# Cells of a software-pipelined transformer kernel set further apart, twin buffers for the experts, and row-maximum products over the whole quarter

## The diff under test

The cells get other times. The mixer's cells lie over 0.76 of a unit instead of 0.70, with empty places after the inverse roots and other steps; the scan's statistics and normalization are cut into more cells. VectorE's splitting of q and k (and of an expert tile's tokens) into a rounded part and a rest becomes a cell of its own, behind the ScalarE copy that it reads. The routing cells (g_...) lie further apart. The row-maximum products are spread over 0.06 to 1 of the quarter instead of 0.16 to 1. The product with the values of a step comes after both halves of the next step's scores; the last one of a quarter falls into the next quarter's gelu stretch, and the copy of its result (keep) is a cell of its own. In the last batch the tiles follow one another singly, 0.1 of a unit apart. The transposed tile, the expert output and the gathered expert rows have two buffers each, with semaphores to match.

```diff
-    first, span = n - 1.25, 0.70
+    first, span = n - 1.25, 0.76
-    names = [("r_stats",), ("r_newton",), ("r_normal",), ("r_turn",), ("r_q",), ("r_k",), ("r_v",), ("r_kt",),
+    names = [("r_stats",), ("r_newton",), None, ("r_normal",), None, ("r_turn",), ("r_q",), ("r_k",), ("r_v",), ("r_kt",),
...
 def when_front(n):
-    out = [(n - 0.48, ("f_stats", n)), (n - 0.46, ("f_newton", n)), (n - 0.44, ("f_normal", n, 0)),
-           (n - 0.43, ("f_normal", n, 1)), (n - 0.40, ("f_turn", n)), (n - 0.37, ("f_q", n)), (n - 0.345, ("f_k", n)),
-           (n - 0.32, ("f_v", n))]
+    out = [(n - 0.475, ("f_stats", n)), (n - 0.455, ("f_newton", n)), (n - 0.42, ("f_normal", n, 0)),
+           (n - 0.41, ("f_normal", n, 1)), (n - 0.39, ("f_turn", n)), (n - 0.365, ("f_q", n)), (n - 0.345, ("f_k", n)),
+           (n - 0.34, ("f_split_q", n)), (n - 0.315, ("f_v", n)), (n - 0.305, ("f_split_k", n))]
     for t in range(NG):
         at = n + (t - 1) / 4
         out.append((at - 0.012, ("f_spread", n, t)))
         for i in range(2 * TT):
-            out.append((at + (BURST + (1 - BURST) * i / (2 * TT)) / 4 + 0.0001, ("max", n, t, i // 2, 1 - i % 2)))
+            out.append((at + (0.06 + 0.94 * i / (2 * TT)) / 4 + 0.0001, ("max", n, t, i // 2, 1 - i % 2)))
     return out
...
             out.append((here, ("s", n, step, 0)))
-            if step:
-                out.append((here + 0.005, ("pv", n, step - 1)))
             out.append((here + (1 - BURST) / TT / 8, ("s", n, step, 1)))
-            if kt == 1 and t:
-                out.append((here + 0.03, ("turn_out", n, t - 1)))
-    return out + [(n + 1.004, ("pv", n, STEPS - 1)), (n + 1.018, ("turn_out", n, NG - 1)), (n + 1.034, ("ctx", n)),
-                  (n + 1.05, ("proj", n))]
+            if kt:
+                out.append((here + (1 - BURST) / TT / 8 + 0.005, ("pv", n, step - 1)))
+            elif t:
+                out += [(at + 0.02, ("pv", n, step - 1)), (here + 0.005, ("keep", n, t - 1)),
+                        (here + 0.035, ("turn_out", n, t - 1))]
+    return out + [(n + 1.01, ("pv", n, STEPS - 1)), (n + 1.022, ("keep", n, NG - 1)),
+                  (n + 1.034, ("turn_out", n, NG - 1)), (n + 1.05, ("ctx", n)), (n + 1.068, ("proj", n))]
 
 
 def when_routing(r):
-    names = (("g_stats", 0.065), ("g_newton", 0.08), ("g_normal", 0.095), ("g_turn", 0.12), ("g_logits", 0.145),
-             ("g_pick", 0.165), ("g_weigh", 0.185))
+    names = (("g_stats", 0.085), ("g_newton", 0.105), ("g_normal", 0.14), ("g_turn", 0.17), ("g_logits", 0.195),
+             ("g_pick", 0.215), ("g_weigh", 0.245))
...
     b = 2 * m + 1
-    out = [(b + 1.215, ("k_rank", m))]
-    out += [(b + 1.25 + 0.0115 * i, ("scatter", m, i)) for i in range(4 * TT)]
+    out = [(b + 1.27, ("k_rank", m))]
+    out += [(b + 1.305 + 0.0115 * i, ("scatter", m, i)) for i in range(4 * TT)]
     for s in range(TILES):
+        if m == RUNS // 2 - 1:
+            at = burst(m, 0) + 0.1 * s
+            out += [(at - 0.25, ("w_load", m, s)), (at - 0.16, ("x_load", m, s)), (at - 0.09, ("x_turn", m, s)),
+                    (at - 0.085, ("x_split", m, s)), (at, ("hid", m, s, 0)), (at + 0.02, ("hid", m, s, 1)),
+                    (at + 0.13, ("out", m, s, 0)), (at + 0.14, ("out", m, s, 1)), (at + 0.145, ("y_store", m, s))]
+            continue
         at, odd = burst(m, s // 2), s % 2
         out.append((at - (0.1 if odd else 0.23), ("w_load", m, s)))
         out.append((at - 0.14 + 0.01 * odd, ("x_load", m, s)))
         out.append((at - 0.08 + 0.03 * odd, ("x_turn", m, s)))
+        out.append((at - 0.05 + 0.03 * odd, ("x_split", m, s)))
...
-        tT_s = sb("tT_s", [P, TILE])
+        tT_s = sb("tT_s", [P, 2, TILE])
...
-        y_sb = sb("y_sb", [P, HALVES * C])
-        y_g = sb("y_g", [P, 2, TT, C])
+        y_sb = sb("y_sb", [P, 2, HALVES * C])
+        y_g = sb("y_g", [P, 2, 2, TT, C])
...
-                if h == 0 and tile:
-                    act.wait_ge(y_out, 16 * tile)
-                act.copy(y_sb[:, C * h:C * (h + 1)], src).then_inc(act_freed, 1)
+                if h == 0 and tile >= 2:
+                    act.wait_ge(y_out[tile % 2], 16 * (tile // 2))
+                act.copy(y_sb[:, tile % 2, C * h:C * (h + 1)], src).then_inc(act_freed, 1)
...
                 if tile >= W_SLOTS:
-                    before = tile - W_SLOTS
-                    pool.wait_ge(act_filled, act_ring.count("out", before // TILES, before % TILES, 1))
+                    pool.wait_ge(y_kept, tile - W_SLOTS + 1)
```

More of the change, by code:

```diff
@@ L149, in when_retention @@
              ("r_spread", 3), ("r_pair", 6), ("r_sum", 2), ("r_pair", 7), ("r_sum", 3),
-             ("r_gn", 0), ("r_gn", 1), ("r_gn", 2), ("r_gn", 3), ("r_out",)]
-    return [(first + span * i / len(names), (name[0], n, *name[1:])) for i, name in enumerate(names)]
+             ("r_gn", 0), None, ("r_gn", 1), ("r_gn", 2), None, ("r_gn", 3), None, ("r_out",)]
+    return [(first + span * i / len(names), (name[0], n, *name[1:])) for i, name in enumerate(names) if name]
 def when_scan(n):
[L155 to L159, removed]
+    first, span = n - 1.25, 0.76
+    names = [("r_stats",), ("r_newton",), None, ("r_normal",), None, ("r_turn",), ("s_gate",), ("s_recip",), ("s_psi",),
+             ("s_rot", 0), ("s_rot", 1), ("s_scan", 0), None, ("s_scan", 1), ("s_back", 0), ("s_back", 1), ("s_phi",),
+             ("s_turn", 0), None, ("s_turn", 1), ("s_stats", 0), ("s_stats", 1), ("s_newton",), None, ("s_scale",),
+             ("s_norm", 0), ("s_norm", 1), ("s_norm", 2), ("s_norm", 3), ("s_out",)]
+    return [(first + span * i / len(names), (name[0], n, *name[1:])) for i, name in enumerate(names) if name]
 def when_front(n):
-    out = [(n - 0.48, ("f_stats", n)), (n - 0.46, ("f_newton", n)), (n - 0.44, ("f_normal", n, 0)),
-           (n - 0.43, ("f_normal", n, 1)), (n - 0.40, ("f_turn", n)), (n - 0.37, ("f_q", n)), (n - 0.345, ("f_k", n)),
-           (n - 0.32, ("f_v", n))]
+    out = [(n - 0.475, ("f_stats", n)), (n - 0.455, ("f_newton", n)), (n - 0.42, ("f_normal", n, 0)),
+           (n - 0.41, ("f_normal", n, 1)), (n - 0.39, ("f_turn", n)), (n - 0.365, ("f_q", n)), (n - 0.345, ("f_k", n)),
+           (n - 0.34, ("f_split_q", n)), (n - 0.315, ("f_v", n)), (n - 0.305, ("f_split_k", n))]
     for t in range(NG):
@@ L421, in build @@
         y_kept = sem("y_kept")
-        y_out = sem("y_out")
-        y_in, combined = sem("y_in"), sem("combined")
+        y_out = [sem(f"y_out{i}") for i in range(2)]
+        y_in, combined = [sem(f"y_in{i}") for i in range(2)], sem("combined")
         def retentions(n):
@@ L865, in scores, with keep @@
                                    ACT.Exp, scale=SCALE).then_inc(act_freed, 1)
[L867 to L870, removed]
+            def keep(n, t):
+                act.wait_ge(a_pv, NG * n + t + 1)
+                act.copy(head_out[:], X[:]).then_inc(a_kept, 1)
             def context(n):
@@ L885, in x_turn @@
                 src = filled("x_turn", m, s)[:, 0:TILE]
-                if tile:
-                    act.wait_ge(x_lo, tile)
-                act.activation(tT_s[:], src, ACT.Identity,
+                if tile >= 2:
+                    act.wait_ge(x_lo, tile - 1)
+                act.activation(tT_s[:, tile % 2, :], src, ACT.Identity,
                                bias=ln_wb[:, 3:4], scale=ln_wb[:, 2:3]).then_inc(act_freed, 1)
@@ L903, in output @@
                 src = filled("out", m, s, h)[:, 0:C]
-                if h == 0 and tile:
-                    act.wait_ge(y_out, 16 * tile)
-                act.copy(y_sb[:, C * h:C * (h + 1)], src).then_inc(act_freed, 1)
+                if h == 0 and tile >= 2:
+                    act.wait_ge(y_out[tile % 2], 16 * (tile // 2))
+                act.copy(y_sb[:, tile % 2, C * h:C * (h + 1)], src).then_inc(act_freed, 1)
             here = {"angles": angles, "r_turn": r_turn, "r_v": r_v, "r_kt": r_kt, "r_spread": r_spread, "r_sum": r_sum,
                     "s_gate": s_gate, "s_turn": s_turn, "f_turn": f_turn, "f_q": f_q, "f_k": f_k,
-                    "f_spread": f_spread, "qm": qm, "s": scores, "pv": pv, "ctx": context, "g_turn": g_turn,
+                    "f_spread": f_spread, "qm": qm, "s": scores, "keep": keep, "ctx": context, "g_turn": g_turn,
                     "g_pick": g_pick, "x_turn": x_turn, "hid": hidden, "out": output}
@@ L1091, in s_phi, with s_stats, s_scale @@
                                   b_phi[:].unsqueeze(1).broadcast_to([P, TT, 2 * P]), ALU.add).then_inc(dve_freed, 1)
[L1093 to L1101, removed]
+            def s_stats(n, i):
+                dve.wait_ge(act_freed, act_ring.count("s_turn", n, i))
+                stats(Hs[i], r_stat[:, TT * i:TT * (i + 1), :], r_mv[:, TT * i:TT * (i + 1), :])
             def s_newton(n):
                 dve.tensor_scalar(r_small[:, 0, :], r_mv[:, :, 1], TINY, None, ALU.add).then_inc(r_var, 1)
-            def s_norm(n, i):
[L1107 to L1115, removed]
```

(56 more changed lines are left out.)

## The computation

```python
x = x + retention(layernorm(x))          # layer 0; 16 heads of 8, decay, group norm
x = x + ffn(layernorm(x))
x = x + scan(layernorm(x))               # layer 1; complex recurrence along the 512 tokens
x = x + ffn(layernorm(x))

def ffn(x):
    h = x + attention(layer_norm(x) * w1 + b1)    # softmax(q k / sqrt(8)) v, 16 heads
    t = layer_norm(h) * w2 + b2
    ti, tw = top_k(softmax(t @ w_gate), 2)        # 2 of 8 experts, weights made to sum to 1
    return h + sum over the two: tw * (gelu(t @ w1[e] + b1[e]) @ w2[e] + b2[e])
```

## Where the time went without the edit

| | |
|---|---|
| time, median of 3 runs | 4222.97 us (4222.05 to 4230.52) |
| the profiled execution | 4230.06 us, span 4228.2 us |
| TensorE busy | 3532.6 us (84%), 24880 matmuls |
| VectorE busy | 2638.7 us (62%) |
| ScalarE busy | 2538.5 us (60%) |
| GpSimd busy | 1732.5 us (41%) |
| granted TensorE clock, mean | 0.896 |
| chain that ended last, by engine | TensorE 49%, VectorE 19%, ScalarE 13%, GpSimd 11%, issue 6% |

### One profiled run, no edit

How to read it: one execution, slowest core, us unless ns; L and a number is a source line. 1 busy time by engine, 2 the same in 40 slices (tenths; PEclk the granted TensorE clock), 3 DMA queues, 4 the chain that set the end, 5 groups by cost and what they waited for, 6 DMA issues and landing times.

```text
span 4228.2 us, 66325 instructions
## 1 busy us (share of the span) xinstructions
PE 3532.6 (84%) x24880; PEld 2195.3 (52%) x24880; DVE 2638.7 (62%) x5618; ACT 2538.5 (60%) x4979; POOL 1732.5 (41%) x2148
## 2 busy tenths in 40 slices
PE   4788998889878798898989989898898888888855
PEld 3445665546445455554645546555464444444544
DVE  4667666665776766666666676566667766666410
ACT  1445666666556576665666666666665566666732
POOL 1113234352544635434363443435344453535254
PEclk8888999989899898898989989999998898988977
DMA  5001222222222222222222222222222222222334
GB/s 166 1 1 39 69 72 84 72 84 77 66 81 78 84 79 74 91 65 86 72 85 87 69 83 67 88 76 86 78 68 84 72 87 74 81 81 69 107 108 136
DMA packets 213795, 330.34 MB, mean 78 GB/s; under 512 B 23912, under 2 KB 170472, under 8 KB 213352
## 3 DMA queue, kind: packets, MB, share of 16 engines
q0 software_dynamic: 50944, 238.57, 17.2%
q1 hardware_dynamic: 162536, 87.53, 7.2%
HBM read 265.46 MB, written 63.19 MB: 78 GB/s over the span
## 4 chain that ended last, share of the span: by engine, by line
PE 49%; DVE 19%; ACT 13%; POOL 11%; issue 6%; DMA 1%; POOLq 0%; DVEq 0%; ACTq 0%
PE bank L720 8%; PE bank L789 8%; PE bank L708 7%; DVE neg_max L1166 6%; POOL y_g L1415 4%; ACT hid L897 3%; ACT probs L864 3%; DVE tn L941 2%; ACT L897 2%; PE two L632 2%; POOL xs L1376 2%; PE bank L536 2%; PE bank L777 1%; PE bank L566 1%; POOL r_small L1301 1%
## 5 line engine op out<-in xcount | busy, mean ns | idle before, releaser
L1166 DVE TENSOR_REDUCE neg_max<-two 128x2 fp32r<-128x1024 f32 x1024 | 1244.6, 1222 | 751.8 <-PE two L688 745.1
L864 ACT ACTIVATE probs<-bank 128x512 f32<-128x512 f32 x2048 | 1098.1, 606 | 305.5 <-PE bank L708 302.4
L708 PE MATMUL bank<-Qs,Km 32*128 32x512 f32 x2048 | 696.4, 516 | 89.0 <-ACT y_sb L906 30.3
L789 PEld LDWEIGHTS bank<-w_rows,hid 128*128 128x128 f32 x3840 | 526.6, 213 | 316.6 <-ACT probs L864 145.5
L720 PE MATMUL bank<-probs,val 128*32 128x512 f32 x4096 | 615.9, 677 | 0.8 <-ACT probs L864 0.2
L789 PE MATMUL bank<-w_rows,hid 128*128 128x128 f32 x3840 | 606.2, 308 | 11.3 <-ACT y_sb L906 9.5
L688 PE MATMUL two<-Km,Qs 32*128 32x512 f32 x2048 | 540.3, 521 | 88.7 <-DVE neg_max L1166 86.6
L906 ACT COPY y_sb<-bank 128x128 f32<-128x128 f32 x480 | 129.9, 271 | 685.2 <-PE bank L789 584.0
L1397 POOL TENSOR_TENSOR t_lo<-tT_s,t_hi 128x256 fp32r<-128x256 f32 x240 | 174.3, 726 | 805.1 <-DVE t_hi L1262 804.4
L708 PEld LDWEIGHTS bank<-Qs,Km 32*128 32x128 f32 x2048 | 272.3, 189 | 421.3 <-ACT probs L864 149.7
L897 ACT ACTIVATE hid<-bank,w_rows 128x256 f32<-128x256 f32 x960 | 384.9, 476 | 64.0 <-PE bank L779 54.9
(11 more groups left out here) (261 smaller groups left out, 5981.0 us busy)
## 6 DMA issues: line engine op xcount, KB each, us to landing
xg<-xs SPq DMA_DIRECT2D x240, 128.0 KB
ys<-y_sb SPq DMA_DIRECT2D x240, 128.0 KB, 1.8
x<-in_x SPq DMA_DIRECT2D x16, 256.0 KB, 4.8
xs<-tn,row_of POOLq DMA_INDIRECT x256
y_g<-ys,row_of POOLq DMA_INDIRECT x256
out<-x SPq DMA_DIRECT2D x16, 256.0 KB, 2.5
xs<-x SPq DMA_DIRECT2D x4, 960.0 KB, 13.9
w_rows<-all_w,w_row_of POOLq DMA_INDIRECT x240, 5.3
```

The source lines that it names most:

```text
L708: pe.matmul(for_act("s", n, step, g)[:], Km[rows, t % 2, P * kt:P * (kt + 1)], Qs[rows, t % 2, :], start=True, stop=True).then_inc(act_fil ...
L789: last = pe.matmul(dst[:, 0:P], hid[:, tile % 2, c, P * h:P * (h + 1)], w2, start=(c == 0), stop=(c == HC - 1))
L864: act.activation(probs[:, step % 2, g, :], filled("s", n, step, g)[:], ACT.Exp, scale=SCALE).then_inc(act_freed, 1)
L1166: dve.tensor_reduce(neg_max[:, t % 2, qt, cols], filled("max", n, t, qt, half)[:].rearrange("p (g k) -> p g k", g=2), AX_X, ALU.max, negat ...
```

## Measured

Change in run time: +6.5%.

The changed kernel takes 4504.17 us (median of 4 runs, 4493.85 to 4514.6) against 4223.17 us: 1.0654 times the time before, 95% interval 1.0633 to 1.0674. The forecast was 4098 us. The profiled execution took 4509.76 us, its span is 4507.8 us.

The account below looks back on a forecast made before the run. TensorE was taken to set the pace, with holes of waiting: 105 us from closing them plus 20 us in the tail make 125 us off 4223.17 us, so 4098 us, 8 in 10 between 4010 and 4195.

Parts of the forecast that it names:

- the matmul count stays as it is; the change only moves work: On TensorE, which sets the pace: an unchanged number of products, with only work moved and reuse waits removed; no size given.
- the maxima, spread into the gelu stretch, wait half as long for VectorE: Row-maximum products wait 76.1 us for VectorE; spread to where VectorE is idle, they should lose half, 38 us.
- The rival that the forecast named: Maxima's products between expert products delay gelu and exponentials about 0.5 us in each of 128 quarters; slower had chance 0.09.
- The 125 us of gain: Whole kernel: the predicted saving, 105 us from TensorE's holes plus 20 us at the end of the span.
- The holes that were counted: TensorE's waits for engines given too little lead: together 173 us to be closed, of which about 105 expected as gain.
- 133 us ahead of the routing transposes: TensorE's wait for the normalization, counted as 124.5 us of 3500: more lead after the inverse root should remove 80 us.
- the 52 us for the gelu ahead of the masked queries: TensorE's wait of 51.9 us, to be filled with a probability-value product and maxima: 15 us gained.
- the 30 us behind the output copy: TensorE's wait of 30.3 us, to go to the second output buffer: 25 us gained.
- the tail: From 4117 to 4197 us: expert tiles staggered singly, with two buffers, should save about 20 us.
- The allowance of 60% for reopening holes: Of 173 us of TensorE's waits some 60%, about 105, expected as gain, since a closed hole often reopens at the next wait.

## Afterwards

### Why the prediction was wrong

The kernel was to become 125 us faster and became 281 us slower. The main cause: the new times of the row-maximum products pull them away from the score products on the other row groups of TensorE, beside which they had run for almost nothing, and TensorE then also spends more of its time at half clock. With only these times put back, the changed kernel takes 4226.08 us, 0.9991 of the time before, so all of the loss is theirs. With those old times, and only the two halves of each step swapped, so that nothing moves in time but 1003 of 1024 steps stand beside a score step on their own row groups, it takes 4437.76 us: 212 us for the lost overlap and the clock that falls with it. In that trace, 0.66 us pass from the start of the score products to the next work instead of 0.43.

- The failed step is "the matmul count stays as it is; the change only moves work". The count did stay at 24880, but the busy time rose by 276 us. The diff showed it: the halves ran as `1 - i % 2`, and a row-maximum cell lay 0.0001 behind a score cell, so that the two always stood on different rows. The time of a cell was also a choice of neighbour, and I read it as one of lead alone. The timeline before showed it too, with both products starting together and ending 0.50 us later:

```profile
2017.32 0.50 PE L708 MATMUL bank<-Qs,Km 32*128 32x512 f32 x2
2017.32 0.50 PE L688 MATMUL two<-Km,Qs 32*128 32x512 f32 x2
```

- As much again comes from the granted clock, which the forecast left out. With the new times TensorE reaches the routing transposes before their normalization is done, and waits 4 us there in 16 quarters; with the old times, products of the scan and of the experts fill that time. In one such quarter the clock fell to 0.50 in the wait and stayed there for 14 us after it; with the old times a wait of 2.6 us in the same quarter was followed by 5.7 us. Filling the wait with needless products alone made the changed kernel 79 us faster (1.0467 instead of 1.0654), though the transposes could start no earlier. On this the Trainium skill, page "TensorE: Matmul & The Clock Gate", section "Why this matters for your kernels", advises against idle gaps between bursts of matmuls, to avoid drops in throughput; the trace agrees: the wait of 4.07 us is followed by half clock, and so is one of 2.60 us.

- Together, as an estimate from one trace of each kernel: expert products of one shape follow each other every 0.11 us at full clock and every 0.21 us at half, so half of TensorE's busy time at a granted clock of 0.50 is counted as lost to the clock. What is left of the busy time is its work at full clock, and grows where products stop overlapping (and by the 240 needless products in the last line).

| | span, us | TensorE idle | work at full clock | lost to half clock |
|---|---|---|---|---|
| kernel before | 4228 | 696 | 3206 | 326 |
| kernel before, new times of the maxima | 4283 | 534 | 3375 | 374 |
| kernel before, halves swapped | 4264 | 631 | 3344 | 290 |
| changed kernel, old times of the maxima | 4223 | 682 | 3156 | 385 |
| the same, halves swapped | 4425 | 608 | 3277 | 540 |
| changed kernel | 4508 | 699 | 3285 | 524 |
| changed kernel, wait filled | 4433 | 647 | 3349 | 437 |

Of the 285 us between the changed kernel's span with the old and with the new times of the maxima, 129 are more work at full clock, which goes with the lost overlap, 139 are half clock and 17 are idle time. Of the 202 us that the swap adds to the span there, 122 are work and 155 are half clock, and 75 us of holes were filled. In the kernel before, the new times of the maxima added 169 us of work and 48 of half clock, but filled 162 us of holes: so they cost 58 us there and 280 in the changed order, where no holes were filled.

- The step that the maxima, spread into the gelu stretch, wait half as long for VectorE was right for the kernel before (35.7 instead of 76.1 us between 500 and 4000 us), where it doesn't show as a gain: the same spread made TensorE idle 161 us less there, and busy 216 us more, and the kernel 1.4% slower. In the changed kernel that wait was 83.5 us.

- The rival that the forecast named (products in the gelu stretch delay the gelu; near 4260 us) had the sign and not the mechanism: the one product of each quarter that the change moves there, moved alone, cost 36 us in the order before and 18 us in the new one, in both cases with 127 pairs fewer.

- The 125 us of gain did not come even without the maxima. The holes that were counted did close: over the whole span 133 us ahead of the routing transposes became 16, and the 52 us for the gelu ahead of the masked queries and the 30 us behind the output copy left the list. But between 500 and 4000 us 109 us opened ahead of the expert products, whose token splits come late on GpSimd (37 us of it behind the scatters, which were set later), and 42 us ahead of a scan product that waits for VectorE's maxima. TensorE's idle time fell by 13 us in all, and by the table the 51 us of work that were saved were lost again to half clock (58 us). Up to the tail nothing was won (4031 us before, 4044 with the old times). The allowance of 60% for reopening holes was the mis-sized term: it was near 0%. The tail gave 17.5 us (from the last product with the values to the end 196.7 us before, 179.2 with the old times), as forecast (20).

What stays open: what brings the clock down in the changed order. The same swap of halves costs 39 us in the order before and 212 us in the changed one. By the table the work grows alike (137 and 122 us) and the idle time shrinks alike (64 and 75 us); what differs is the half clock, which takes 37 us less in the one and 155 us more in the other. Long waits are only a part of it: between 500 and 4000 us, 48 of the clock's 101 falls in the changed kernel, and 43 of 102 with the halves swapped, come with no hole of TensorE of over 1 us in the 7 us before them; in the kernel before it is 8 of 89. No run isolates what makes these falls.

### What to carry to other kernels

Products that use only part of TensorE's rows have a price that depends on their neighbour in program order: before moving one, see in the timeline whether it starts together with another, and count such pairs before and after. When cells of a software pipeline are retimed, check each move alone: here one line cost 280 us, and the rest of the change closed waits of some 200 us and opened nearly as many elsewhere. And price a wait of TensorE with the stretch behind it: one of 4 us was followed by 14 us at half clock, and needless products in 16 such waits were worth 79 us over the kernel. Where busy time grows and the work doesn't, split it by the granted clock before looking for its cause.

### What the hardware showed

Two score products and two row-maximum products on four different row groups start within 0.01 us and take the time of one (0.50 us shown, 0.43 us to the next work). A row-maximum step that stands alone takes as long: in the changed kernel's timeline the next work follows it after 0.43 us. The same view has eight expert products at full clock and at half:

```profile
2118.47 0.50 PE L697 MATMUL two<-Km,Qs 32*128 32x512 f32 x2 [1.13 <-DVE neg_max L1171]
2118.90 1.16 PE L798 MATMUL bank<-w_rows,hid 128*128 128x128 f32 x8
...
2133.75 2.08 PE L798 MATMUL bank<-w_rows,hid 128*128 128x128 f32 x8
```

So a step beside no score product costs 0.43 us, one beside a score step on its own rows 0.23 us, and one beside a score step on the other rows almost nothing. The Trainium skill says, page "TensorE: Matmul & The Clock Gate", section "Part 3: Packing small matmuls — row/col tiling", that matmuls placed in different 32x32 tiles of the array can run at the same time. The trace agrees for tiles in different row groups.

The routing normalization is slow where GpSimd is at work. In the changed kernel's timeline, four normalization instructions take 4.43 us while GpSimd works on a scan's rotation:

```profile
2119.64 4.43 DVE L949 TENSOR_SCALAR tn<-z,m_mv,m_small 128x128 f32<-128x128 f32 x4 [1.23 <-POOL m_small L1310]
...
2120.17 1.26 POOL L1348 TENSOR_TENSOR arena<-arena,sin_t 128x512 f32<-128x512 f32 x1
...
2121.39 1.26 POOL L1349 TENSOR_TENSOR arena<-arena,cos_t 128x512 f32<-128x512 f32 x1
2122.73 1.26 POOL L1350 TENSOR_TENSOR arena<-arena 128x512 f32<-128x512 f32 x1
2124.00 1.21 DVE L1098 TENSOR_TENSOR arena<-two,b_phi 128x1024 f32<-128x1024 f32 x1
2124.13 1.12 PE L545 MATMUL bank<-ident,tn 128*128 128x128 f32 x4 [4.07 <-DVE tn L949]
```

Four of the same shape, for the attention's normalization in the kernel before, took 1.11 us at 2025.91 us, with GpSimd idle. Over the changed kernel's whole trace, the 66 instructions of this shape and line that overlap a GpSimd tensor_tensor take 0.65 to 1.42 us each, and the 221 that overlap no GpSimd work 0.33 to 0.35 us. That fits what the Trainium skill states, page "SBUF — State Buffer", section "Who interferes with whom": VectorE and GpSimd share a pair of ports that one of them can hold for a whole instruction while the other waits, and tensor_scalar is among the VectorE instructions that can take it. No run here moved the rotation away, so as the cause it is argued and not shown. It doesn't explain the wait of 4 us by itself either: with the old times the same four instructions take 4.44 us, and TensorE waits 0.18 us for them, since it has other products to do.
